# Keeping the transposed rows of x in DRAM between the two parts of a graph layer kernel

## The edit

The first part keeps what TensorE transposed: ScalarE copies each transposed tile out of PSUM a second time, in plain fp32, into `xt_all`. The rows of a macro step are interleaved over its four tiles there, so the copy writes every fourth element to put them back in node order. One more store for each macro step puts `xt_all` (512 KB) into a new DRAM tensor `xt_rows`. In the second part SyncE loads the transposed tile (128 KB, rows of 1 KB) from `xt_rows`; ScalarE and VectorE split it from SBUF instead of from PSUM, and the two fp32 transposes of x for each tile are gone from TensorE. The rows of x themselves are still loaded.

```diff
@@ first part, SyncE
+                        sp.wait_ge(xt_kept, 2 * MT * u + (MT * c + tiles_of(c)))
+                        sp.dma_start(tile_columns(u, c), xt_all[:, c % 2, 0:nq, :, :].rearrange("p t k n -> p t (k n)")).then_inc(xt_stored[c % 2], 16)
@@ first part, ScalarE
+                    def keep_columns(c, q):
+                        bank = xt_bank[q % 2][:, 0:D].rearrange("p (k n) -> p k n", k=KC)
+                        if c < MACROS - 1:
+                            nc.scalar.activation(xt_all[:, c % 2, :, :, :].rearrange("p t k (j q) -> p t k j q", q=MT)[:, :, :, :, q],
+                                                 bank.rearrange("p k (t j) -> p t k j", t=MT), ACT.Copy).then_inc(xt_kept, 1)
+                            return
...
                     def high(u, c, q):
                         k = MT * c + q
                         act.wait_ge(xt2_done, 2 * MT * u + (k + 1))
+                        if q == 0 and c >= 2:
+                            act.wait_ge(xt_stored[c % 2], 16 * u + 16 * (c // 2))
+                        keep_columns(c, q)
                         if k >= 2:
                             act.wait_ge(amm_done, 2 * MT * u + (k - 1))
@@ second part, SyncE
+                    def load_columns(u, c):
+                        if c >= AS:
+                            sp.wait_ge(S["xl_done"], XS * u + (c - AS + 1))
+                        first = (NT - 1) * P if c == NT - 1 else (XS * u + c) * P
+                        sp.dma_start(xt[:, c % AS, :], xt_rows[bass.ds(first, P), :]).then_inc(xt_loaded[c % AS], 16)
@@ second part, TensorE
                     def transposes(u, c):
-                        pe.wait_ge(x_loaded[c % XS], 16 * u + 16 * (c // XS + 1))
                         pe.wait_ge(S["sel16_ready"], XS * u + (c + 1))
                         if c >= 1:
-                            pe.wait_ge(S["xl_done"], XS * u + c)
                             pe.wait_ge(S["selt_copied"], XS * u + c)
-                        for k in range(KC):
-                            nc.tensor.transpose(b_xt[:, k * P:(k + 1) * P], xs[:, c % XS, k * P:(k + 1) * P], ident[:, :])
                         for r in range(FAST):
                             last = nc.tensor.transpose(b_selt[:, r * P:(r + 1) * P], sel16[:, c % 3, r, :], ident16[:, :])
@@ second part, ScalarE
                     def x_high(u, c):
-                        act.wait_ge(S["xt_done"], XS * u + (c + 1))
+                        act.wait_ge(xt_loaded[c % AS], 16 * (XS // AS) * u + 16 * (c // AS + 1))
...
-                        nc.scalar.activation(xh[:, c % 2, :, :].rearrange("p k n -> p (k n)"), b_xt, ACT.Copy).then_inc(S["xh_done"], 1)
+                        nc.scalar.activation(xh[:, c % 2, :, :].rearrange("p k n -> p (k n)"), xt[:, c % AS, :], ACT.Copy).then_inc(S["xh_done"], 1)
@@ second part, VectorE
                     def x_low(u, c):
                         dve.wait_ge(S["xh_done"], XS * u + (c + 1))
-                        dve.wait_ge(S["selt_copied"], XS * u + (c + 1))
-                        nc.vector.tensor_tensor(xl[:, c % 2, :, :].rearrange("p k n -> p (k n)"), b_xt,
+                        nc.vector.tensor_tensor(xl[:, c % 2, :, :].rearrange("p k n -> p (k n)"), xt[:, c % AS, :],
@@ second part, GpSimd
                     def differ(u, c):
+                        pool.wait_ge(x_loaded[c % XS], 16 * u + 16 * (c // XS + 1))
```

More of the change, by code:

```diff
@@ L78, in build @@
         xb_rows = nc.dram_tensor("xb_rows", [N, D], F32, kind="Internal").ap()
+        xt_rows = nc.dram_tensor("xt_rows", [NT * P, KC * P], F32, kind="Internal").ap()
         xa_rows = nc.dram_tensor("xa_rows", [N, 2, D], F32, kind="Internal").ap()
@@ L290, in build @@
         xt2_done = sem("xt2_done")
+        xt_kept = sem("xt_kept")
+        xt_stored = [sem(f"xt_stored{n}") for n in range(2)]
         high2_done = sem("high2_done")
@@ L329, in build @@
             rows = tb("rows", [P, 2, MT, D], F32)
+            xt_all = tb("xt_all", [P, 2, MT, KC, P], F32)
             parts = tb("parts", [P, 2, MT, 2, D], F32R)
@@ L357, in node_rows, with tile_columns @@
                 return t[bass.ds((2 * u + c) * (MT * P), MT * P), :].rearrange("(p q) d -> p q d", q=MT), P, MT
+            def tile_columns(u, c):
+                first = (MACROS - 1) * MT * P if c == MACROS - 1 else (2 * u + c) * (MT * P)
+                return xt_rows[bass.ds(first, tiles_of(c) * P), :].rearrange("(t p) n -> p t n", p=P)
             with nc.Block() as block:
@@ L385, in _ @@
                     sp.wait_ge(a_stored[1], 16 * (MACROS // 2))
+                    sp.wait_ge(xt_stored[0], 16 * ((MACROS + 1) // 2))
+                    sp.wait_ge(xt_stored[1], 16 * (MACROS // 2))
                     sp.wait_ge(rows_placed, 64)
@@ L472, in _ @@
                 def _(act):
+                    def keep_columns(c, q):
[4 more added lines that the diff above has]
+                            return
+                        for t in range(LAST_MT):
+                            a = -(-(t * P - q) // LAST_MT) if t else 0
+                            z = min(TAIL_P, -(-((t + 1) * P - q) // LAST_MT))
+                            n = LAST_MT * a + q - t * P
+                            last = nc.scalar.activation(xt_all[:, c % 2, t, :, n:n + LAST_MT * (z - a - 1) + 1:LAST_MT], bank[:, :, a:z], ACT.Copy)
+                        last.then_inc(xt_kept, 1)
                     def high(u, c, q):
@@ L664, in build @@
             xl = tb("xl", [P, 2, KC, P], F32R)
+            xt = tb("xt", [P, AS, KC * P], F32)
             part = tb("part", [P, AS, 2, D], F32R)
@@ L717, in build @@
             gamma_p, beta_p = banks[6][:, 0:D], banks[6][:, D:2 * D]
-            b_xt, b_selt, b_mselt = banks[7][:, 0:D], banks[7][:, D:D + FAST * P // 2].bitcast(F16), banks[7][:, D:D + P]
+            b_selt, b_mselt = banks[7][:, D:D + FAST * P // 2].bitcast(F16), banks[7][:, D:D + P]
             with nc.Block() as block:
@@ L816, in build @@
             x_loaded = [sem(f"x_loaded{n}") for n in range(XS)]
+            xt_loaded = [sem(f"xt_loaded{n}") for n in range(AS)]
             a_loaded = [sem(f"a_loaded{n}") for n in range(AS)]
@@ L870, in tile_rows @@
                 return t[bass.ds((XS * u + c) * P, rows_of(c)), :]
-            LOAD, LOAD_PARTS, STORE = 4, 2, -5
+            LOAD, LOAD_COLUMNS, LOAD_PARTS, STORE = 4, 3, 2, -5
             with nc.Block() as block:
@@ L902, in _ @@
                     with sp.If(rounds["SP"] <= FAST):
-                        run(sp, ((LOAD, load), (LOAD_PARTS, load_parts), (STORE, store)), -LOAD, NT - STORE)
+                        run(sp, ((LOAD, load), (LOAD_COLUMNS, load_columns), (LOAD_PARTS, load_parts), (STORE, store)), -LOAD, NT - STORE)
                     with sp.Else():
-                        in_turn(sp, (load, load_parts, further, store), further)
+                        in_turn(sp, (load, load_columns, load_parts, further, store), further)
                     for n in range(3):
```

## What the kernel has to compute

```python
h = concat([x[row], x[col]])
msgs = silu(h @ W1.T + b1) @ W2.T + b2
agg = segment_sum(msgs, row) / (cnt + 1e-8)
gi = agg @ w_ih.T + b_ih
gh = x @ w_hh.T + b_hh
r = sigmoid(i_r + h_r); z = sigmoid(i_z + h_z); n = tanh(i_n + r * h_n)
x_new = (1 - z) * n + z * x
y = gamma * (x_new - mu) / sqrt(var + 1e-5) + beta
out = layernorm(x + y)
```

## Baseline

| | |
|---|---|
| time, median of 3 | 3431.88 us (3431.1 to 3432.66) |
| the profiled execution's own time | 3432.02 us |
| span of its profile | 3430.3 us |
| first part | about the first 920 us of the span |
| TensorE matmul busy | 98% |
| VectorE busy | 89% |
| ScalarE busy | 69% |
| GpSimd busy | 78% |

### One profiled run, no edit

How to read it: one execution, slowest core, us unless ns; L and a number is a source line. 1 busy time by engine, 2 the same in 40 slices (tenths; PEclk the granted TensorE clock), 3 DMA queues, 4 the chain that set the end, 5 groups by cost and what they waited for, 6 DMA issues and landing times.

```text
span 3430.3 us, 90152 instructions
## 1 busy us (share of the span) xinstructions
PE 3355.9 (98%) x22746; PEld 2992.2 (87%) x22747; DVE 3057.0 (89%) x10198; ACT 2363.8 (69%) x5982; POOL 2678.5 (78%) x3189
## 2 busy tenths in 40 slices
PE   6999999999899999999999999999999999999998
PEld 5888888888688888888888888888888888888887
DVE  6888888888589999999999999999999999999998
ACT  4666666666477777777777777777777777777776
POOL 3666666666578888888888888888888888888886
PEclk9999999999899999999999999999999999999999
DMA  5666666666434444444343444444434444444443
GB/s 173 238 239 237 234 239 240 234 239 242 167 116 123 125 124 124 123 125 126 121 127 122 127 120 127 121 127 121 127 121 127 121 126 125 123 125 124 127 121 88
DMA packets 271310, 517.69 MB, mean 151 GB/s; under 512 B 55334, under 2 KB 157766, under 8 KB 258856
## 3 DMA queue, kind: packets, MB, share of 16 engines
q1 hardware_dynamic: 214984, 414.38, 37.5%
q0 software_dynamic: 56288, 102.89, 9.7%
HBM read 311.44 MB, written 205.62 MB: 151 GB/s over the span
## 4 chain that ended last, share of the span: by engine, by line
PE 71%; DVE 1%; issue 0%; POOL 0%; ACT 0%; DMA 0%; SPq 0%; POOLq 0%; DVEq 0%; ACTq 0%
PE bank L932 47%; PE bank L989 5%; PE bank L981 3%; PE bank L966 3%; PE bank L967 3%; PE bank L976 3%; PE bank L995 3%; PE bank L919 2%; PE bank L998 1%; PE bank L921 1%; POOL sb_msg_l L1297 0%; DMA sb_part<-xa_rows 0%; DVE sb_xn L1155 0%; ACT sb_mh L1025 0%; DVE sb_stats L1160 0%
## 5 line engine op out<-in xcount | busy, mean ns | idle before, releaser
L1278 POOL DMA_INDIRECT sb_got<-xb_rows,sb_slot x782 | 779.4, 997 | 143.5 <-issue 129.2
L630 POOL DMA_INDIRECT edge_table<-sb_pay,sb_index x586 | 574.0, 980 | 196.4 <-issue 186.0
L932 PE MATMUL bank<-sb_whh,sb_xh 128*128 128x512 f32 (+1 forms) x3128 | 711.0, 349 | 0.0
L932 PE MATMUL bank<-sb_wc,sb_mh 128*128 128x512 f32 (+1 forms) x3128 | 682.1, 340 | 0.0
L1297 POOL TENSOR_TENSOR sb_msg_l<-sb_msg,sb_msg_h 128x512 fp32r<-128x512 f32 x391 | 564.1, 1443 | 85.2 <-ACT sb_msg L1041 81.8
L932 PEld LDWEIGHTS bank<-sb_wc,sb_mh 128*128 128x128 f32 x3128 | 507.3, 188 | 89.4
L932 PEld LDWEIGHTS bank<-sb_whh,sb_xh 128*128 128x128 f32 x3128 | 480.1, 190 | 35.7
L1072 ACT ACTIVATE sb_cand<-sb_cand_in 128x256 f32<-128x256 f32 x391 | 163.5, 418 | 399.3 <-DVE sb_cand_in L1143 399.3
L932 PE MATMUL bank<-sb_whh,sb_xl 128*128 128x512 f32 (+1 forms) x1564 | 402.6, 339 | 0.0
L932 PE MATMUL bank<-sb_wc,sb_ml 128*128 128x512 f32 (+1 forms) x1564 | 402.2, 338 | 0.0
L1025 ACT ACTIVATE sb_mh<-bank 128x384 fp32r<-128x384 f32 x391 | 192.2, 492 | 260.9 <-PE bank L989 260.9
(11 more groups left out here) (148 smaller groups left out, 9339.7 us busy)
## 6 DMA issues: line engine op xcount, KB each, us to landing
sb_part<-xa_rows SPq DMA_DIRECT2D x390, 256.0 KB, 3.0
xa_rows<-sb_parts SPq DMA_DIRECT2D x97, 1024.0 KB
sb_xs<-in_x_dram SPq DMA_DIRECT2D x390, 128.0 KB, 2.0
out_dram<-sb_out_sb SPq DMA_DIRECT2D x390, 128.0 KB
sb_x<-in_x_dram SPq DMA_DIRECT2D x97, 512.0 KB
xb_rows<-sb_rows SPq DMA_DIRECT2D x97, 512.0 KB
sb_got<-xb_rows,sb_slot POOLq DMA_INDIRECT x782
edge_table<-sb_pay,sb_index POOLq DMA_INDIRECT x586
```

What stands on the lines that cost most here:

```text
L630: pool.indirect_dma_start(table, bass.IndirectOffsetOnAxis(ap=index[:, c % 2, n:n + 1], axis=0), pay[:, c % 2, n:n + 1], None, bounds_chec ...
L932: mm = nc.tensor.matmul(bank, left(k), right[:, k, a:z], start=first and n == 0, stop=last and n == 5, skip_group_check=put)
L1278: pool.indirect_dma_start(got[:, c % 3, r * D:(r + 1) * D], None, xb_rows, bass.IndirectOffsetOnAxis(ap=slot[:, (c // GROUP) % 2, r, c % G ...
```

## A guess before measuring

TensorE looked like the limit of both parts, though its transposes of x lay beside the second part's loop. 3432 - 8 + 6 + 10 = 3440 us, between 3400 and 3500; chances 0.27 faster, 0.28 same, 0.45 slower.

## Measured

Run time went up by 4.8%.

The changed kernel took 3595.98 us (3593.74 to 3598.69, three runs) against 3431.88 us: slower by 164 us, a ratio of 1.0479 with a 95% interval of 1.0455 to 1.0502. The forecast was 3440 us in a range of 3400 to 3500.

What follows compares the result with a forecast made beforehand.

Steps and rivals of the forecast that it cites:

- the split was taken as neutral: Second part: the sum of terms holds none for VectorE's subtraction reading its first operand from SBUF instead of PSUM.
- taking the transposes off TensorE gains next to nothing: Second part: without its 0.22 us of x transposes, TensorE would wait about 0.2 us a tile for the mean.
- Its 1409.76: Second part, one tile: when TensorE would have been free for the mean's transposes, 0.02 us too late for its data.
- The 8 us: Second part: predicted gain from dropping the transposes of x, 0.02 us a tile.
- 6 us by the second copy on ScalarE: First part: ScalarE's waits of 0.82 us a tile take in a 0.4 us copy; VectorE may be delayed a little.
- its term of 10: First part: 10 us more because the queue is nearly full and ScalarE waits for the new stores by macro step.
- 0.68 and 23 points: First part's queue: busy share of 0.68 before, plus about 23 points for added packets at 66 ns each, 207 us.
- a looser loop at 3389 us: Second part, fast side: earlier TensorE work loosens the loop in half of 0.22 us, first part hiding everything: 3389 us.
- a full queue that stretches the first part by 8% at 3505 us: First part, slow side: a full DMA queue could stretch it by 8%, to about 3505 us.

## Looking back

### Why the prediction was wrong

**Main cause.** The kernel went from 3432 to 3596 us because VectorE's subtraction for the low piece of x got its first operand from SBUF instead of PSUM. With both operands in SBUF it gets in the way of GpSimd's subtraction for the low piece of the messages (`msg_l`), which grew from 1446 to 1856 ns and holds up the sum of the messages. With that one operand read from a bank in PSUM (other values, the same shape) and all else as changed, the kernel took 3466.8 us, 129 us less, and `msg_l` 1425 ns; with only that operand moved to SBUF in the kernel before, it took 3524.7 us, 93 us more, and `msg_l` 1813 ns. The other 34 us came from the first part, where the new store gave back one of its two buffers too late: the changed first part with the old second part took 3465.8 us.

**The step that failed: the split was taken as neutral.** The prediction summed what TensorE, ScalarE and the DMA queues gain or lose and gave the subtraction no term, as it takes 0.42 us from either source (416 and 419 ns measured). That length was right. The price is paid by its neighbour: VectorE operations with two SBUF inputs delay GpSimd's `msg_l`, and this could be read before the change. Two tiles in the timeline of the kernel before (start us, us; `xn` is the new state of x on VectorE, `xl` the subtraction that was changed):

```profile
1412.55 0.42 DVE L1155 SCALAR_TENSOR_TENSOR sb_xn<-sb_zd,sb_cand 128x256 f32<-128x256 f32 x1
1412.74 1.28 POOL L1297 TENSOR_TENSOR sb_msg_l<-sb_msg,sb_msg_h 128x512 fp32r<-128x512 f32 x1
1412.88 0.41 DVE L1112 TENSOR_TENSOR sb_xl<-bank,sb_xh 128x256 fp32r<-128x256 f32 x1
...
1418.84 1.49 POOL L1297 TENSOR_TENSOR sb_msg_l<-sb_msg,sb_msg_h 128x512 fp32r<-128x512 f32 x1 [0.20 <-ACT sb_msg L1041]
1418.86 0.41 DVE L1155 SCALAR_TENSOR_TENSOR sb_xn<-sb_zd,sb_cand 128x256 f32<-128x256 f32 x1
1419.19 0.41 DVE L1112 TENSOR_TENSOR sb_xl<-bank,sb_xh 128x256 fp32r<-128x256 f32 x1
```

`xn` has two SBUF inputs. In the first tile 0.23 us of it overlap `msg_l`, which takes 1.28 us; in the second all 0.41 us do, and it takes 1.49. Both leave about 1.05 to 1.08 us for `msg_l` alone. Between 1500 and 2500 us 24 tiles with 0.23 us of overlap took 1.28 us on average, and 131 with 0.41 took 1.48; the other three, with no `xn` beside them, took 1.19, so that 1.07 is not the length without `xn` in every place. `xl`, with one of its inputs in PSUM, lies wholly inside `msg_l` in both tiles and adds nothing that shows. After the change the same place reads:

```profile
2006.32 1.91 POOL L1332 TENSOR_TENSOR sb_msg_l<-sb_msg,sb_msg_h 128x512 fp32r<-128x512 f32 x1 [0.61 <-ACT sb_msg L1076]
2006.43 0.42 DVE L1189 SCALAR_TENSOR_TENSOR sb_xn<-sb_zd,sb_cand 128x256 f32<-128x256 f32 x1
...
2006.76 0.42 DVE L1146 TENSOR_TENSOR sb_xl<-sb_xt,sb_xh 128x256 fp32r<-128x256 f32 x1
```

Now both overlap, and 1.07 + 0.42 + 0.42 = 1.91 us. From there the delay runs along the engines' lists: `msg_l` comes 0.41 us later, TensorE's sum waits for it, VectorE waits 0.32 us a tile for the sum (87.0 us in 269 tiles), and the candidate's input stands behind that wait. The tile step grew by the same 0.33 us.

The Trainium skill, SBUF — State Buffer, section "Who interferes with whom", has this as a rule: "A DVE instruction with two SBUF inputs contends with a GpSimd instruction that reads SBUF", and one with at most one SBUF input, outside VectorE's 2-port modes, does not. The tiles above agree, and so do the two runs that move the one operand. The same section says that the order of issue decides which of the two waits. In the changed kernel's tile `msg_l` is recorded as starting 0.11 us ahead of `xn`, and yet `xn` took its usual 0.42 us and `msg_l` grew, and so in 97 tiles between 1500 and 2500 us; as far as GpSimd's recorded starts can be trusted, the measurement goes the other way there.

**Right: taking the transposes off TensorE gains next to nothing.** The prediction read in one tile that the scaled sum ended at 1409.73 and the transposes of the mean began at 1409.78, so that TensorE's 0.22 us of transposes lay beside the loop, and gave the second part 8 us. Its 1409.76, when TensorE would have been free, stands in none of the rows that it names; the line that gives it to 0.01 us, the weight loads in front, is this one:

```profile
1409.54 0.21 PEld L921 LDWEIGHTS bank<-sb_ident,sb_sel 128*128 128x128 f16 x2
```

With the operand back in PSUM, the kernel with the load and without the transposes took 3466.8 us, and the changed first part with the old second part 3465.8 us: no gain that shows. TensorE's 0.22 us a tile turned into a wait for the mean of about that length: in the kernel with the operand back in PSUM the weight loads of the mean's transposes waited 65.7 us in 315 tiles, 0.21 us each. The 8 us did not come.

**Right in direction, too small: the first part.** It was to lose 6 us by the second copy on ScalarE, and 10 us because ScalarE waits for stores in a nearly full queue. The copy takes 0.63 us where 0.4 was assumed and still costs nothing: without the store the kernel took 3433.4 us, ratio 1.0003 (0.9994 to 1.0013). ScalarE's idle time takes it in, as was said. The store costs all 34 us, more than three times its term of 10. That ScalarE would wait for it by macro step was right; that a queue with little room makes this cost does not hold: with four buffers instead of two, the queue 85% busy and the same bytes, the kernel took 3432.9 us. The queue was also less full than forecast. 0.68 and 23 points make 0.91, and the DMA engines' busy share with four buffers was 0.87: the added packets took about 51 ns each and not 66 (an estimate: (0.850 - 0.661) x 16 x 760 us over 82305 - 37111 packets, each the run with four buffers less the kernel before). Whether a store would land sooner in an emptier queue was not tested. It needs 5.9 us from issue to landing and is issued last of its macro step's three. In the changed kernel's timeline:

```profile
398.53 0.39 SPq L381 DMA_DIRECT2D xt_rows<-sb_xt_all  x1
...
404.49 0.64 ACT L491 ACTIVATE sb_xt_all<-bank 128x256 f32<-128x256 f32 x1 [0.60 <-DMA xt_rows<-sb_xt_all]
405.38 0.42 DVE L586 TENSOR_TENSOR sb_xt_low<-bank,sb_xt_high 128x256 fp32r<-128x256 f32 x1 [0.40 <-ACT sb_xt_high L509]
```

The copy (L491) waits 0.60 us for the buffer, the high piece stands behind the copy in ScalarE's list, VectorE waits 0.40 us for the high piece, its reads of the ranks come later, and TensorE waits for them: its weight loads 77.4 us and its matmuls 31.0 us out of 760, against 41.1 and 6.9 before.

**The range.** The two ways out of the middle that were worked out, a looser loop at 3389 us and a full queue that stretches the first part by 8% at 3505 us, both lie just outside the stated 3400 to 3500. The case that came, a delay handed from VectorE to GpSimd, was neither.

### What to carry to other kernels

When an operand of a VectorE operation moves between PSUM and SBUF, look not only at that operation but at the GpSimd operation that runs beside it: count the SBUF inputs, and if they become two, add the overlap to one of the two operations (here mostly GpSimd's) and follow who waits for it. Work taken off the busiest engine is worth only as much as the engine is later than its next input; here, of 0.22 us a tile, nothing that shows. For a new store, ask when its buffer is needed again, and not only how full the queue will be. Here that was two macro steps on, and the store, issued last and 5.9 us on its way, came up to 1.8 us too late; one more pair of buffers took the first part's loss away.

### What the runs showed of the hardware

- The DMA engines carried 297 GB/s at a busy share of 0.87 over the first part, with four buffers, and the kernel's time did not move (3432.9 against 3431.75 us).
- ScalarE's copy of a 128x256 fp32 tile from PSUM to SBUF took 378 ns before and 436 after when it wrote neighbouring elements (the high piece), and 632 ns when it wrote every fourth. The Trainium skill, SBUF — State Buffer, section "Door 1: The DMA port swizzle", says that each access which crosses to a new line of 16 bytes pays a penalty; a step of four fp32 elements crosses one each time, and the 196 to 254 ns more would fit. The same note counts a stride of 4 fp32 as free, which would not. No run here varied the step, so the cause was not tested.
- VectorE's operations became longer beside GpSimd's as well: `o_sb`, with two SBUF inputs and GpSimd's `diff` (x less the candidate) beside it, took 1123 ns on average in the changed kernel and 755 before, while `diff` went from 922 to 789 ns. In the kernel before with only the subtraction's operand moved to SBUF, `o_sb` took 590 ns and `diff` 989. How long each took went with small shifts in time: from 1500 to 2500 us in the changed kernel, in the 87 tiles where `o_sb` was recorded as starting 0.2 us ahead of `diff`, they took 1.25 and 0.76 us, and in the 46 where it was 0.1 us, 0.84 and 0.86.
